# Last slots, down blocks, additions of down and row sums put in another order

### Which function is being tuned?

```python
def attn(u, Wl, bl, Wb, Wc, Dp):             # D = 1024, N = 256
    lam = sigmoid(einsum('btd,nd->btn', u, Wl) + bl)
    Bu = einsum('btd,nd->btn', u, Wb)
    H = scan(lambda h, lam_t, bu_t: lam_t * h + bu_t)      # along T = 4096
    return einsum('btn,dn->btd', H, Wc) + u * Dp

def ffn(x, w_gate, w_up, w_down):            # HIDDEN = 3072, int32 weights / 127
    gate, up = einsum('bsd,hd->bsh', x, wg), einsum('bsd,hd->bsh', x, wu)
    return einsum('bsh,dh->bsd', silu(gate) * up, wd)

x = layernorm(u + attn(u, ...))
x = layernorm(x + ffn(x, ...))
```

### Which lines change?

The slots that run inside the feed-forward stage are put five or four products apart where they were three apart. The down blocks of a group before move behind the up block of the next group's first unit, with one list of places for the last group and one for the others, and the loads of the down weights and their sums move with them. In a down block, GpSimd adds p1 into three quarters of the rows and p5 into one, and VectorE adds the banks straight into the rows, where there was a partial sum in `v_sb` and `w_sb`. At the end of each `m` the sums of the last down weights come ahead of the last up block's hidden rows, the sums of the next gate and up weights go into the down blocks q1 and q2, and the norm of the last row pair of `m` = 0 goes into the next gate block. In each slot VectorE and ScalarE do the row sum, the statistics and the scan ahead of the operands of `X`.

```diff
-DOWN_AT = {(0, "gate"): (0,), (0, "up"): (1, 2), (1, "gate"): (3,),
-           (1, "up"): (), (2, "gate"): (), (2, "up"): ()}
+DOWN_AT = ({(0, "gate"): (), (0, "up"): (0, 1), (1, "gate"): (2,), (1, "up"): (3,)},
+           {(0, "gate"): (), (0, "up"): (0, 1, 2), (1, "gate"): (3,), (1, "up"): ()})
-                BLOCKS += [("down", _m, _n - 1, q) for q in DOWN_AT[_u, _kind] if _n]
+                BLOCKS += [("down", _m, _n - 1, q) for q in DOWN_AT[_n == NG - 1].get((_u, _kind), ()) if _n]
+TAIL = (2, 7, 12, 17, 22, 26)
             g = 7 * i + idx
-            return S_FF + g // 3 if g % 3 == 2 and S_FF + g // 3 < S_END else None
+            return S_FF + TAIL.index(g) if g in TAIL else None
...
 # gpsimd: loads of the down weights, and a down block
-                    if u == 1 and w == 1:
+                    if (u, w) == ((1, 1) if n // GU == NG - 1 else (2, 0)):
...
-                    e.wait_ge(s_p5, k + 1)
+                    e.wait_ge(s_p1, k + 1)
+                    for row in (part(a, 1), part(b, 0), part(b, 1)):
+                        e.tensor_tensor(out=row, in0=row, in1=p1[:, :], op=OP.add).then_inc(s_a1, 1)
+                    e.wait_ge(s_p5, k + 1)
+                    e.wait_ge(s_a1, 3 * i + 3)
                     e.tensor_tensor(out=part(b, 1), in0=part(b, 1), in1=p5[:, :], op=OP.add).then_inc(s_a5, 1)
-                    e.wait_ge(s_v, k + 1)
-                    e.tensor_tensor(out=part(a, 1), in0=part(a, 1), in1=v_sb[:, :], op=OP.add).then_inc(s_av, 1)
-                    e.wait_ge(s_w, k + 1)
-                    e.tensor_tensor(out=part(b, 0), in0=part(b, 0), in1=w_sb[:, :], op=OP.add).then_inc(s_aw, 1)
...
 # tensor, down block: what a bank waits for
                 if idx == P6 and i >= 1:
-                    e.wait_ge(s_w, K_DN[i - 1] + 1)
+                    e.wait_ge(s_r22, i)
                 if idx == P7:
-                    e.wait_ge(s_v, k + 1)
+                    e.wait_ge(s_q6, i + 1)
...
 # scalar: a slot, and the last norms of m = 0
                 if 1 <= q <= NQ:
                     norm(q - 1, (q - 1) % NXB)
-                if 2 <= q < NQ + 2 and q % 2 == 1:
-                    x_sums_hi(q - 2)
...
+                if 2 <= q < NQ + 2 and q % 2 == 1:
+                    x_sums_hi(q - 2)
+                        if idx == P5 and m >= 1 and n == 0 and w == 0:
+                            for c in range(2):
+                                norm(NQ + m * 8 - 2 + c, 2 + c)
-                    if n == NG - 1 and at[0] == 3:
+                    if m == NM - 1 and n == NG - 1 and at[0] == 3:
...
 # vector: a slot
-                if 2 <= q < NQ + 2:
-                    if not odd and q >= 4:
-                        x_odd_lo(q - 3)
-                    if odd:
-                        x_sums(q - 2)
-                    else:
-                        x_even_lo(q - 2)
...
                     e.wait_ge(s_r, q + 1)
                     stats(q, q % NXB)
+                if 2 <= q < NQ + 2:
+                    if not odd and q >= 4:
+                        x_odd_lo(q - 3)
+                    if odd:
+                        x_sums(q - 2)
+                    else:
+                        x_even_lo(q - 2)
...
 # vector: sums of weights, and a down block
-                        if idx == P1 and (w == 1 or i == 0):
-                            if i + 1 < len(K_GU):
-                                sum_gu(i + 1)
+                        if idx == P1 and (i == 0 or w == 1 and n < NU - 1):
+                            sum_gu(i + 1)
+                        if idx == P1 and w == 1 and n == NU - 1:
+                            sum_wd(G, 2)
+                        if idx == P1 and w == 1 and u == 0 and n >= GU:
+                            sum_wd(G - 1, 2)
...
-                    if w == 1 and i + 2 < len(K_GU):
+                    if w == 1 and n < NU - 1:
                         sum_gu(i + 2)
-                    if u == 2 and w == 0:
+                    if n // GU == NG - 1 and (u, w) == (2, 0):
                         sum_wd(G, 0)
                         sum_wd(G, 1)
-                    if u == 2 and w == 1:
-                        sum_wd(G, 2)
+                    if n // GU < NG - 1 and (u, w) == (2, 1):
+                        sum_wd(G, 0)
+                    if n // GU >= 1 and (u, w) == (0, 0):
+                        sum_wd(G - 1, 1)
...
-                    e.scalar_tensor_tensor(out=v_sb[:, :], in0=bank(5), scalar=SQ, in1=p1[:, :],
-                                           op0=OP.mult, op1=OP.add).then_inc(s_v, 1)
+                    e.wait_ge(s_a1, 3 * i + 1)
+                    e.scalar_tensor_tensor(out=part(a, 1), in0=bank(5), scalar=SQ, in1=part(a, 1),
+                                           op0=OP.mult, op1=OP.add).then_inc(s_q6, 1)
...
-                    e.scalar_tensor_tensor(out=w_sb[:, :], in0=bank(5), scalar=SQ, in1=p1[:, :],
-                                           op0=OP.mult, op1=OP.add).then_inc(s_w, 1)
+                    e.scalar_tensor_tensor(out=part(b, 0), in0=bank(5), scalar=SQ, in1=part(b, 0),
+                                           op0=OP.mult, op1=OP.add).then_inc(s_q7, 1)
-                    e.tensor_tensor(out=part(b, 1), in0=part(b, 1), in1=w_sb[:, :],
-                                    op=OP.add).then_inc(s_r22, 1)
+                    e.scalar_tensor_tensor(out=part(b, 1), in0=bank(5), scalar=SQ, in1=part(b, 1),
+                                           op0=OP.mult, op1=OP.add).then_inc(s_r22, 1)
...
+                    if m < NM - 1 and n == NG - 1 and at[0] in (1, 2):
+                        sum_gu(2 * NU * (m + 1) + at[0] - 1)
```

More of the change, by code:

```diff
@@ L192, in build_nc @@
         s_hhi, s_hlo = S("hh_hi"), S("hh_lo")
-        s_a5, s_av, s_aw = S("acc_p5"), S("acc_v"), S("acc_w")
+        s_a1, s_a5, s_q6, s_q7 = S("acc_p1"), S("acc_p5"), S("acc_P6"), S("acc_P6_P7")
         s_r11, s_r22, s_r12, s_r21 = S("r11"), S("r22"), S("r12"), S("r21")
@@ L536, in _ @@
                         if idx == P6 and i >= 1:
-                            e.wait_ge(s_w, K_GU[i - 1] + 1)
+                            e.wait_ge(s_w, i)
                         if idx == P5 and i >= 1:
@@ L544, in _ @@
                         if idx == P7:
-                            e.wait_ge(s_v, k + 1)
+                            e.wait_ge(s_v, i + 1)
                         if idx == P3:
@@ L673, in _ @@
                             if k >= 1:
-                                e.wait_ge(s_w, k)
+                                if BLOCKS[k - 1][0] == "down":
+                                    e.wait_ge(s_a1, 3 * (K_DN.index(k - 1) + 1))
+                                else:
+                                    e.wait_ge(s_w, i)
                             e.copy(out=p1[:, :], in_=bank(0)).then_inc(s_p1, 1)
@@ L709, in _ @@
                     e.wait_ge(s_dq, 7 * i + P1 + 1)
-                    e.wait_ge(s_w, k)
+                    if BLOCKS[k - 1][0] == "down":
+                        e.wait_ge(s_a1, 3 * i)
+                    else:
+                        e.wait_ge(s_w, K_GU.index(k - 1) + 1)
                     e.mul(out=p1[:, :], in_=bank(4), mul=SQ).then_inc(s_p1, 1)
@@ L803, in slot @@
                                          op0=OP.mult, op1=OP.add).then_inc(s_scan, 1)
-                if q == NQ + 1:
-                    x_odd_lo(NQ - 1)
                 if k < NT and j >= 2 and k >= NPRE:
@@ L822, in slot @@
                     stats(q, q % NXB)
+                if 2 <= q < NQ + 2:
[3 more added lines that the diff above has]
+                        x_sums(q - 2)
+                    else:
+                        x_even_lo(q - 2)
+                if q == NQ + 1:
+                    x_odd_lo(NQ - 1)
             n_ws = 0
@@ L910, in _ @@
                             e.wait_ge(s_p1, k + 1)
-                            if k >= 1 and BLOCKS[k - 1][0] == "down":
-                                e.wait_ge(s_av, K_DN.index(k - 1) + 1)
                             e.tensor_tensor(out=v_sb[:, :], in0=p1[:, :], in1=bank(1),
@@ L928, in _ @@
                             e.wait_ge(s_gp, 7 * i + P7 + 1)
-                            if k >= 1 and BLOCKS[k - 1][0] == "down":
-                                e.wait_ge(s_aw, K_DN.index(k - 1) + 1)
                             e.tensor_tensor(out=w_sb[:, :], in0=p1[:, :], in1=bank(1),
                                             op=OP.add).then_inc(s_w, 1)
-                            e.wait_ge(s_w, k + 1)
+                            e.wait_ge(s_w, i + 1)
                             e.wait_ge(s_p5, k + 1)
@@ L943, in _ @@
                                 hidden_a(U)
-                            if left_low is not None and w == 0 and u == 0:
-                                low(left_low, 1)
-                                left_low = None
                         if idx == P4:
                             e.wait_ge(s_gp, 7 * i + P4 + 1)
-                            e.wait_ge(s_w, k + 1)
```

(38 more changed lines are left out.)

### What does the profiler show before the change?

How to read it: one execution, slowest core, us unless ns; L and a number is a source line. 1 busy time by engine, 2 the same in 40 slices (tenths; PEclk the granted TensorE clock), 3 DMA queues, 4 the chain that set the end, 5 groups by cost and what they waited for, 6 DMA issues and landing times.

```text
span 1218.8 us, 16265 instructions; the slowest of 8 cores (1208.7 to 1218.8 us)
## 1 busy us (share of the span) xinstructions
PE 1118.3 (92%) x5120; PEld 504.6 (41%) x5120; DVE 822.7 (68%) x1177; ACT 365.5 (30%) x439; POOL 278.0 (23%) x300
## 2 busy tenths in 40 slices
PE   6899989986899999999999688999999999999875
PEld 2344444433344444444444233444444444444332
DVE  3432468797785687578766855686768568756865
ACT  3322454453331222122222323222223122212323
POOL 0002667430001211220122043001220221121034
PEclk9899999997999999999999899999999999999988
DMA  8433442655643581556356666342564358155414
GB/s 240 139 105 110 158 147 97 163 164 191 159 74 87 155 169 23 152 123 143 67 157 141 179 231 193 64 79 64 156 141 84 87 156 173 19 156 128 98 41 166
DMA packets 46595, 157.81 MB, mean 129 GB/s; under 512 B 4656, under 2 KB 4656, under 8 KB 46000
## 3 DMA queue, kind: packets, MB, share of 16 engines
q1 hardware_dynamic: 36144, 119.03, 28.8%
q0 software_dynamic: 10368, 37.75, 20.3%
HBM read 145.23 MB, written 49.28 MB: 160 GB/s over the span
## 4 chain that ended last, share of the span: by engine, by line
PE 69%; DVE 13%; issue 8%; DMA 4%; POOL 3%; ACT 2%; DVEq 1%; SPq 0%; POOLq 0%; ACTq 0%
PE pp L551 38%; PE pp L494 19%; PE pp L431 9%; DMA uf<-ut_pre 2%; DVE stat L770 2%; DVE hh L857 2%; POOL rstd L351 1%; PE pp L450 1%; DVE xb L819 1%; ACT xb L595 1%; DMA xb<-x_s 1%; PE pp L462 1%; DMA out<-xb 1%; DVE hF L883 1%; DVE g L880 1%
## 5 line engine op out<-in xcount | busy, mean ns | idle before, releaser
L551 PE MATMUL pp<-X,wgu 128*128 128x512 bf16 x2688 | 595.7, 383 | 13.8 <-DVE v_sb L913 5.2
L551 PEld LDWEIGHTS pp<-X,wgu 128*128 128x128 f16 x2688 | 263.7, 99 | 340.7 <-issue 34.7
L494 PE MATMUL pp<-wd,hh 128*128 128x512 f16 x1344 | 298.4, 381 | 37.9 <-DVE wd L849 22.5
L494 PEld LDWEIGHTS pp<-wd,hh 128*128 128x128 bf16 x1344 | 131.0, 98 | 202.4 <-issue 49.2
L416 POOL TENSOR_TENSOR xb<-xb,p 128x512 f32<-128x512 f32 x32 | 40.5, 1265 | 427.6 <-ACT p L717 426.4
L431 PE MATMUL pp<-u_hi,w_hi 128*128 128x512 bf16 x256 | 100.0, 390 | 15.6 <-DVE u_lo L730 15.1
L664 ACT CAST hh<-hF 128x2048 bf16<-128x2048 f32 (+1 forms) x48 | 80.9, 1685 | 90.3 <-DVE hF L883 83.7
L675 ACT COPY p<-pp 128x512 f32<-128x512 f32 x48 | 28.1, 585 | 242.4 <-PE pp L551 242.4
L431 PE MATMUL pp<-u_lo,w_hi 128*128 128x512 bf16 x256 | 99.7, 390 | 0.0
L431 PE MATMUL pp<-u_hi,w_lo 128*128 128x512 bf16 x256 | 99.4, 388 | 0.0
L857 DVE TENSOR_TENSOR hh<-hF,hh 128x2048 bf16<-128x2048 f32 (+1 forms) x48 | 96.7, 2018 | 0.0
(11 more groups left out here) (86 smaller groups left out, 1142.3 us busy)
## 6 DMA issues: line engine op xcount, KB each, us to landing
x_s<-xb SPq DMA_DIRECT2D x64, 512.0 KB, 7.3
xb<-x_s SPq DMA_DIRECT2D x64, 512.0 KB, 4.8
wgu<-wgu POOLq DMA_DIRECT2D x48, 512.0 KB, 7.1
wd<-wd POOLq DMA_DIRECT2D x24, 512.0 KB, 15.5
uf<-ut_pre SPq DMA_DIRECT2D x16, 512.0 KB, 5.9
uf<-ut_main SPq DMA_DIRECT2D x16, 512.0 KB, 3.7
xb<-u_main SPq DMA_DIRECT2D x16, 512.0 KB, 5.6
out<-xb SPq DMA_DIRECT2D x16, 512.0 KB, 3.1
```

The lines of the kernel that those rows point to most:

```text
L494: t = e.matmul(bank(4 + BANK[idx]), hh[(G * GU + u) % NSL][:, o:o + P], part(wd[u], D_OP[idx]), start=u == 0 and lo == 0 and not GOES_ON[idx],
L551: t = e.matmul(bank(BANK[idx]).rearrange("p (g t) -> p g t", g=4), wgu[i % NW][:, o:o + P], x_rhs(X_OP[idx], lo, dc), start=dc == 0 and lo ...
```

### How fast was the old version?

| | before |
|---|---|
| time, median of 3 | 1223.27 us |
| the profiled execution: time, span | 1220.74 us, 1218.8 us |
| span of the eight cores | 1208.7 to 1218.8 us |
| TensorE matmul busy | 1118.3 us (92%) |
| VectorE, ScalarE, GpSimd busy | 822.7, 365.5, 278.0 us |
| chain that ended last: TensorE, VectorE, issue | 69%, 13%, 8% |

### What happened to the run time?

Slower: a run takes 1.1% more time than it did.

| | before | after |
|---|---|---|
| median time | 1222.39 us | 1236.8 us |
| lowest time | 1221.04 us | 1231.85 us |
| span of the profiled execution, core by core | 1208.7 to 1218.8 us | 1224.8 to 1236.8 us |

The ratio of the times is 1.0113, with a 95% interval of 1.0081 to 1.0145: the kernel became about 14 us slower. Medians include every run; ratios leave out the slow ones, in which the cores of a die ran at a lower clock, and without these no difference of medians given here changes by more than 1 us. Slightly different medians of before belong to the groups of runs that were timed together.

The account below looks back on a forecast made before the run. TensorE was taken to bound the kernel, its matmuls busy for 92% of the span, with only its waiting movable. The terms 17 + 4 + 7 + 14 = 42 us took 1223 to 1181 us, range 1165 to 1200.

Parts of the forecast that it names:

- The step that failed: First norm's last slots: wider spacing and row sums ahead of operands give back 12 us of TensorE's waits, 14 with clock.
- The step that was wrong in sign: Down blocks: regrouped additions, later row loads and the moved norm save perhaps 4 of 7.8 us waiting for the partial sum.
- The term for the ends: End of each half: earlier weight sums let some 16 products run under hidden rows' arithmetic, 7 to 10 us each, 17 in all.
- The term for the later down blocks: Between groups: down blocks behind the up block find the hidden halves ready, saving 7 us of 7.6.
- The way to the other side: GpSimd's additions and operands behind row sums hold TensorE; only weight sums at the ends pay: about 1207 us, within 2% (0.11).

### Why was the prediction wrong?

The forecast was 1181 us, 42 us faster; measured were 1236.8, 14 us slower. The main cause is the order within the slots of the first norm: with that order alone put back the changed kernel took 1215.67 us (21.1 us less), and that order alone, put into the kernel before, made it 1245.88 us (23.1 us more).

**The step that failed: "Slots 5 products apart instead of 3, and row sums ahead of operands, should give back 12 us, with clock 14".** It counted that an earlier row sum brings the chain behind it forward (sum, statistics, deviation, norm, transposes), and left out that the norm stands in ScalarE's queue behind other work. In VectorE's new order the operands of `X` come behind the scan and the row sum, and each of these waits for a product of the same slot on TensorE: between 129 and 400 us VectorE stood 30.5 us before row sums for TensorE on core 0, where it had stood 19.6. ScalarE's cast of the row differences needs the operands, and the copy of the next transposed rows and the norm stand behind that cast. In the trace ScalarE's idle time before that cast went from 10.5 to 44.9 us on core 0, that before the copy for VectorE's low half from nothing listed to 21.7, and TensorE's waits for normed rows from 20.7 to 30.5. The stage of these slots, from its first product to the first of the feed-forward stage, went from 108.7 to 123.8 us, and back to 111.3 with the old order. The Trainium skill, "PSUM — Partial Sum Buffer", section "Engine vs sequencer instructions", says that the queues of ScalarE, VectorE and GpSimd are strict first in, first out; this trace agrees: ScalarE stood idle 6.37 us before the cast at 164.86 and began the norm, with three other instructions between, at 169.66, though the norm's operands had been ready since 164.24. With the operands behind the scan alone the kernel took 1233.08 us, so the place behind the scan costs about 11 us and that behind the row sum about 12 more; with ScalarE's cast moved alone it took 1223.45 us, no measurable difference. VectorE's order without the later cast was not run. What the wider spacing gives was not run by itself. With the slot order and the additions put back, TensorE still waits 16.8 us for normed rows, 3.9 less than before, and the first half with the last slots takes 444.7 us against 449.1 on core 0; nothing there shows a gain near 14 us.

**The step that was wrong in sign: the regrouped additions, with later row loads and the last norm of the first half out of the way, were to "give perhaps 4".** The additions cost 10.2 us: with them put back alone the changed kernel took 1226.64 us. (The norm's move went as meant: a wait of 2.54 us in the next gate block is gone.) In a down block the release of bank 5 now goes over GpSimd's first addition, and in the trace GpSimd makes it behind the reciprocal deviations of the block before. At the ends TensorE stood 2.4 to 2.9 us for it three times over, and some of the next products went at the lower clock level (18 products in 5.73 us at a granted clock of 0.70, against 4.04 us at 1.00).

**The term for the ends, 17 us, had the right mechanism and was a little too large.** It let the first products of the last down blocks run while the hidden rows are still being made, once the weight sums are done. The wait for these sums, 12.09 us, became 3.65 + 0.66 us for hidden rows at the end of the first half, and from the last up product to that place in the second down block where bank 5 is needed again the two ends gained 13.4 us on core 0. The additions took the gain back: the two ends together took 119.4 us before, 120.0 with the whole change, and 109.4 with the additions put back. With the slot order back too they took 106.7, 12.7 us less than before, against 17 + 4 in the sum.

**The term for the later down blocks, 7 us, is right as far as its own wait goes.** All six waits for hidden halves between the groups, 7.6 us, are gone. What that is worth was not run alone, and other waits grew: those for `v_sb` in the gate and up blocks from 5.2 to 16.4 us. The blocks of the second half went from 411.6 to 405.0 us on core 0, and to 404.1 to 404.3 in the other kernels that keep these places; 2.54 us of that are the wait that the moved norm made.

**The way to the other side named both mechanisms and priced them far too low.** It said that GpSimd's additions ahead of the bank's release and operands delayed behind row sums could hold TensorE anew, and gave 1207 us as if they could only eat their own gains. They cost 31 us: without both the kernel took 1206.0 us, with both 1236.8. The range was too narrow for the same reason: a reordering that lengthens a chain through three engines can cost more than it was meant to save.

### What carries over to other kernels?

Before moving work behind another instruction on an in-order engine, list what that instruction waits for, and who waits, on other engines' queues, for the work that is moved: here work that was free to run was put behind a wait for TensorE, and a second engine's whole queue stood behind it. Read from the waits of the engine that ends the chain (here ScalarE's norm) whether it stands for its own operand or for its place in the queue; a gain from bringing the operand earlier exists only while nothing ahead in that queue comes later for it. When an addition is moved to a less busy engine, look at what stands ahead of it there at the moment that matters, not at that engine's share of the span (23%).

### What did the hardware show beyond that?

The length of a stand alone did not tell what clock the next products got: at the last end of the changed kernel, 42 products behind a stand of 2.59 us took 9.22 us, and 42 behind one of 2.41 us took 10.91. The granted clock over the second group of products is 0.84, that over the first 1.00, and no run here separates why. The last end of the changed kernel had a granted clock of 0.83 on the mean, that of before 0.86.

Less settled: VectorE's subtraction into `X` of 128x2048 took 2.28 us as a rule and 4.42 us once, at 172.5, while GpSimd worked on rows of 128x1024 next to it. The regrouping put a sum from the bank (0.69 us) in the place of VectorE's sum of `w_sb` into the rows, 1615 ns each, and its busy time on core 0 is 799.1 us against 824.3 with the additions put back. These 25 us bought nothing here: the kernel with more work on VectorE was the faster one.
